# Early gathers for the second unit, and one more unit of a shared layer moved to the next stage

## The diff under test

GpSimd issues the gathers of unit 1 directly behind those of unit 0 in both stages, instead of in slot -1 behind the first unit's scales. The shared layer of unit 6 leaves the causal stage: its turned copy is kept in `hT[0]`, and the retention stage computes two shared layers. The first products of units 6 and 7 and the second product of unit 6 stand ahead of its slots, unit 7's first product in PSUM banks that are still free; the second product of unit 7 stands in slot 0 behind the first part of unit 0's feed-forward layer.

```diff
@@ -68,6 +68,7 @@
 AHEAD = 4
 GROUPS = ((0, 4), (4, 8), (8, 12), (12, 14), (14, 16))
 RANKED_WITH = {2: 0, 4: 1, 6: 2}
+LEFT = 2
 CHOSEN_WITH = {1: 0, 3: 1, 5: 2, 6: 3, 7: 4}
 SWAPPED = np.r_[1:9, 0]
 
@@ -1608,9 +1609,10 @@
             ranks_at = {g: ps[:, bank, o:o + 36] for g, bank, o in ((0, Y, 400), (1, Y, 400), (2, Y, 400), (3, 1, 0), (4, 2, 0))}
             v_at = ps[0:WI, F, 0:CB * D // 2]
             rows_of = lambda u: slice(u * CT, (u + 1) * CT)
+            hT_of_out = lambda u: hT[0 if u == NU - 2 else 1]
             slots = range(-1, NU + 2)
             real = lambda u: 0 <= u < NU
-            shared = lambda u: 0 <= u < NU - 1
+            shared = lambda u: 0 <= u < NU - LEFT
 
             @block.sync
             def _(sp):
@@ -1714,12 +1716,12 @@
                 def route_logits(u):
                     pe.wait_ge(hT_made[1], u + 1)
                     if u > 0:
-                        pe.wait_ge(mlp_taken, u)
+                        pe.wait_ge(mlp_taken, min(u, NU - LEFT))
                     if u in RANKED_WITH:
                         route.rank(pe, RANKED_WITH[u], ranks_at[RANKED_WITH[u]])
                     for j in range(CT):
                         for k in range(2):
-                            mm = pe.matmul(y_logits[:, j * 9:(j + 1) * 9], hT[1][:, k, j * TR:(j + 1) * TR],
+                            mm = pe.matmul(y_logits[:, j * 9:(j + 1) * 9], hT_of_out(u)[:, k, j * TR:(j + 1) * TR],
                                            tab["gate1"][:, k, :], start=(k == 0), stop=(k == 1))
                     mm.then_inc(logits_ps, 1)
 
@@ -1798,7 +1800,7 @@
             def _(act):
                 def turned_copy(n, u):
                     act.wait_ge(turned[n], u + 1)
-                    act.activation(hT[n][:, :, :], ps[0:DH, TB, :].rearrange("p (k n) -> p k n", k=2)[:, :, 0:CW],
+                    act.activation((hT_of_out(u) if n else hT[0])[:, :, :], ps[0:DH, TB, :].rearrange("p (k n) -> p k n", k=2)[:, :, 0:CW],
                                    ACT.Copy).then_inc(hT_made[n], 1)
 
                 def qk_copy(u, q):
@@ -1895,6 +1897,7 @@
                     pool.tensor_tensor(x, x, bc(maxes[j].unsqueeze(2), [WI, HEADS, L]), ALU.subtract).then_inc(centered, 1)
 
                 gather_unit(0)
+                gather_unit(1)
                 for s in slots:
                     b, e = s - 1, s + 1
                     if real(b):
@@ -1902,7 +1905,7 @@
                         center(b, 1)
                     if real(e):
                         scale_of(0, e)
-                    if real(s + 2):
+                    if real(s + 2) and s >= 0:
                         gather_unit(s + 2)
                     if real(b):
                         scale_of(1, b)
@@ -2038,7 +2041,7 @@
             o_ps, o_added, logits_ps, logits_taken = names("o_ps o_added logits_ps logits_taken")
             com_ps, com_made, com_out, com_taken = names("com_ps com_made com_out com_taken")
             last = NU - 1
-            com_hidden = big[1]
+            com_hidden = (big[1], big[0])
 
             X = [f[:, 0, :, :] for f in found]
             R = [A0[0], A0[1], A1[0]]
@@ -2062,6 +2065,7 @@
             nb4 = [small[0][0:TR, 48 + n * 2:50 + n * 2] for n in range(4)]
 
             QK, SO, TB, F, Y = 0, 2, 4, 5, 7
+            COM_BANKS = ((F, F + 1, F), (QK, QK + 1, SO))
             part = lambda bank, half, rows, cols: ps[0:rows, bank, half * HALF:half * HALF + cols]
             o_at = [part(SO, 1, 128, CW), part(SO + 1, 1, 128, CW), part(SO, 0, 128, CW)]
             y_at = ps[0:TR, Y, 0:CT * D].rearrange("p (t n) -> p t n", t=CT)
@@ -2152,20 +2156,24 @@
                     if h == 2:
                         mm.then_inc(pv_ps, 1)
 
-                def shared_layer():
+                def shared_first(i):
                     for q in range(3):
-                        if q == 2:
+                        if (i, q) == (0, 2):
                             pe.wait_ge(com_made, 1)
                         for n in (2 * q, 2 * q + 1):
                             for k in range(2):
-                                mm = pe.matmul(part(F + q % 2, n % 2, 128, CW), tab["com1"][:, k, n * 128:(n + 1) * 128], hT[1][:, k, :],
-                                               start=(k == 0), stop=(k == 1))
+                                mm = pe.matmul(part(COM_BANKS[i][q], n % 2, 128, CW), tab["com1"][:, k, n * 128:(n + 1) * 128],
+                                               hT[i][:, k, :], start=(k == 0), stop=(k == 1))
                         mm.then_inc(com_ps, 1)
-                    pe.wait_ge(com_made, 3)
+
+                def shared_second(i):
+                    pe.wait_ge(com_made, i * 3 + 3)
+                    if i:
+                        pe.wait_ge(com_taken, i)
                     for j in range(CT):
                         for k in range(FM):
                             o = k * CW + j * TR
-                            mm = pe.matmul(y_at[:, j, :], com_hidden[:, o:o + TR], tab["com2"][:, k, :], start=(k == 0), stop=(k == FM - 1))
+                            mm = pe.matmul(y_at[:, j, :], com_hidden[i][:, o:o + TR], tab["com2"][:, k, :], start=(k == 0), stop=(k == FM - 1))
                     mm.then_inc(com_out, 1)
 
                 def ffn_at(m):
@@ -2194,7 +2202,7 @@
                     elif u > 0:
                         pe.wait_ge(mlp_added, u)
                     else:
-                        pe.wait_ge(com_taken, 1)
+                        pe.wait_ge(com_taken, LEFT)
                     pe.wait_ge(hid_made, u * 2 + 2)
                     for j in range(CT):
                         for k in range(FM):
@@ -2261,7 +2269,9 @@
                                            tab["gate3"][:, k, :], start=(k == 0), stop=(k == 1))
                     mm.then_inc(logits_ps, 1)
 
-                shared_layer()
+                shared_first(0)
+                shared_first(1)
+                shared_second(0)
                 for s in slots:
                     f, b, t, p = s, s - 1, s - 2, s - 3
                     if real(b):
@@ -2278,6 +2288,8 @@
                         route_logits(p)
                     if real(f):
                         ffn_first(f, (0, 1))
+                    if f == 0:
+                        shared_second(1)
                     if real(t):
                         group_var(t)
                     if t == NU - 1:
@@ -2353,12 +2365,16 @@
                     act.wait_ge(v_ps, u + 1)
                     act.activation(v[u % 2], ps[0:TR, F:F + 2, 0:RH * RV], ACT.Copy).then_inc(v_made, 1)
 
-                for q in range(3):
-                    act.wait_ge(com_ps, q + 1)
+                def shared_gelu(i, q):
+                    act.wait_ge(com_ps, i * 3 + q + 1)
                     for n in (2 * q, 2 * q + 1):
-                        ins = act.activation(com_hidden[:, n * CW:(n + 1) * CW], part(F + q % 2, n % 2, 128, CW), ACT.Gelu,
+                        ins = act.activation(com_hidden[i][:, n * CW:(n + 1) * CW], part(COM_BANKS[i][q], n % 2, 128, CW), ACT.Gelu,
                                              bias=tab["bcom1"][:, n:n + 1])
                     ins.then_inc(com_made, 1)
+
+                for q in range(3):
+                    shared_gelu(0, q)
+                shared_gelu(1, 0)
                 for s in slots:
                     f, b, t, p, e = s, s - 1, s - 2, s - 3, s + 1
                     if real(b):
@@ -2371,6 +2387,9 @@
                         squares(t)
                     if real(e):
                         apply(0, e, X[e % 2], X[e % 2])
+                    if e == 0:
+                        shared_gelu(1, 1)
+                        shared_gelu(1, 2)
                     if real(f):
                         gelu(f, 0)
                         gelu(f, 1)
@@ -2530,6 +2550,11 @@
                     dve.wait_ge(logits_ps, u + 1)
                     dve.tensor_copy(logits[:, rows_of(u), 0:8], y_logits.rearrange("p (t n) -> p t n", t=CT)).then_inc(
                         logits_taken, 1)
+
+                def take_common(i):
+                    dve.wait_ge(com_out, i + 1)
+                    dve.tensor_tensor(common[:, rows_of(NU - LEFT + i), :], y_at, bc(tab["bcom2"][:, :].unsqueeze(1), [TR, CT, D]),
+                                      ALU.add).then_inc(com_taken, 1)
 
                 def rank_values(g):
                     route.take_rank(dve, g, ranks_at[g])
@@ -2566,10 +2591,8 @@
                         weigh(b, 0)
                     if real(e):
                         measure(1, e, X[e % 2])
-                    if e == 0:
-                        dve.wait_ge(com_out, 1)
-                        dve.tensor_tensor(common[:, rows_of(last), :], y_at, bc(tab["bcom2"][:, :].unsqueeze(1), [TR, CT, D]),
-                                          ALU.add).then_inc(com_taken, 1)
+                    if e < LEFT:
+                        take_common(e)
                     if real(b):
```

## What the kernel has to compute

```python
def _L1_attn_ref(x, W_attn, b_attn, W_proj, b_proj):   # causal, 12 heads
    ...
    att = jax.nn.softmax(jnp.where(causal, att, -jnp.inf), axis=-1)
    y = jnp.einsum('bhqk,bhkd->bhqd', att, v)
    return y.transpose(0, 2, 1, 3).reshape(B, T, C) @ W_proj + b_proj

def _L1_ffn_ref(x, Ws, bs, W1, b1, W2, b2):            # 9 experts, expert 0 is shared
    route_prob = jax.nn.softmax(xt @ Ws + bs, axis=-1)
    p = jnp.max(route_prob, axis=-1)
    routes = jnp.argmax(route_prob, axis=-1)
    h = jax.nn.gelu(jnp.einsum('td,edf->tef', xt, W1) + b1, approximate=False)
    out = jnp.einsum('tef,efd->ted', h, W2) + b2
    common = out[:, 0, :]
    ...
    final = jnp.where((routes == 0)[:, None], common * scaling, pe * sel + (1.0 - pe) * common)

h = _layernorm(h + _L1_attn_ref(h, ...))
h = _layernorm(h + _L1_ffn_ref(h, ...))
h = _layernorm(h + _L2_attn_ref(h, ...))   # no keys are left with 49 tokens an image: a bias
h = _layernorm(h + _L2_ffn_ref(h, ...))
h = _layernorm(h + _L3_attn_ref(h, ...))   # retention, 6 heads, group norm, gate
```

## Baseline

| what | value |
| --- | --- |
| median of 3 runs | 1124.54 us (1121.95 to 1125.17) |
| profiled execution | 1119.97 us, span 1118.2 us |
| mean granted TensorE clock | 0.913 of full speed |
| TensorE busy | 937.8 us (84%) |
| VectorE / ScalarE / GpSimd busy | 39% / 36% / 33% |
| causal attention stage, first gather to the last route table | about 378.6 to 604.7 us |
| retention stage, its first matmul | 694.1 us |

### Its profile

One profiled execution on the slowest core, in us unless ns is written; L12 is line 12 of the kernel. 1 busy time (PEld: TensorE's weight loads), 2 busy tenths in 40 slices (PEclk: granted clock), 3 DMA queues, 4 the chain that ended last, 5 costly groups with the idle time before them and its releaser, 6 DMA issues. The chain is left out here.

```text
span 1118.2 us, 25102 instructions
## 1 busy us (share of the span) xinstructions
PE 937.8 (84%) x8723; PEld 830.3 (74%) x8723; DVE 432.4 (39%) x1283; ACT 402.9 (36%) x1029; POOL 367.9 (33%) x594
## 2 busy tenths in 40 slices
PE   7973999999999378999985998689999999639983
PEld 6963898898988367888874897567777777428883
DVE  3665010110111234455445111246677866462222
ACT  1221343444444134555642442223444442113331
POOL 0436111111111243433211221244655544214653
PEclk9985999999999776999997999789999999659998
DMA  8742788788888250100002895000000000017883
GB/s 241 200 107 90 256 276 263 262 274 271 272 269 281 66 190 20 27 19 23 7 7 79 266 284 200 5 7 7 12 12 12 13 7 7 6 34 257 271 258 102
DMA packets 60237, 147.04 MB, mean 131 GB/s; under 512 B 15354, under 2 KB 35718, under 8 KB 54856
## 3 DMA queue, kind: packets, MB, share of 16 engines
q1 hardware_dynamic: 52504, 132.61, 37.0%
q0 software_dynamic: 6912, 13.06, 4.4%
q10 hardware_dynamic: 752, 0.43, 0.1%
HBM read 129.87 MB, written 16.20 MB: 131 GB/s over the span
## 5 line engine op out<-in xcount | busy, mean ns | idle before, releaser
L1097 PE MATMUL ps<-hid,wB 128*128 128x128 f32 x1216 | 146.4, 279 | 9.9 <-ACT hid L1150 9.8
L1097 PEld LDWEIGHTS ps<-hid,wB 128*128 128x128 f32 x1216 | 140.8, 194 | 15.8 <-ACT hid L1150 15.6
L1009 PE MATMUL ps<-xT,wA 128*128 128x128 f32 x712 | 94.8, 282 | 0.6 <-ACT xT L1143 0.5
L1009 PEld LDWEIGHTS ps<-xT,wA 128*128 128x128 f32 x712 | 90.5, 198 | 1.3 <-ACT xT L1143 0.9
L655 POOL COPY row_next<-row_of 128x1 int32 x50 | 9.1, 181 | 223.0 <-PE ps L1003 223.0
L1156 ACT ACTIVATE hid<-ps,bias 128x128 f32<-128x128 f32 x152 | 43.3, 368 | 100.3 <-PE ps L1097 100.3
L420 POOL DMA_INDIRECT xin<-h_rows,row_next x64 | 64.2, 1003 | 45.7 <-POOL row_next L655 37.8
L1150 ACT ACTIVATE hid<-ps,bias 128x128 f32<-128x128 f32 x152 | 43.4, 368 | 53.8 <-DMA bias<-e_d 42.8
L1194 DVE SCALAR_TENSOR_TENSOR zT<-ps,wC,zhi 64x128 f32<-64x128 f32 x38 | 13.0, 343 | 125.9 <-ACT zhi L1161 125.9
L1014 PE MATMUL ps<-xT,wA 64*128 64x128 f32 x712 | 60.9, 299 | 0.0
L1191 DVE COPY yo<-ps 128x192 f32<-128x192 f32 x38 | 13.6, 358 | 118.6 <-PE ps L1115 118.6
(11 more groups left out here) (348 smaller groups left out, 2095.3 us busy)
## 6 DMA issues: line engine op xcount, KB each, us to landing
wB<-e_b SPq DMA_DIRECT2D x38, 1024.0 KB, 5.6
wA<-e_a SPq DMA_DIRECT2D x36, 576.0 KB, 4.8
wB<-e_b SPq DMA_DIRECT2D x34, 576.0 KB, 5.2
wA<-e_a SPq DMA_DIRECT2D x39, 384.0 KB, 4.6
wC<-e_c SPq DMA_DIRECT2D x38, 224.5 KB
slots_out<-common SPq DMA_DIRECT2D x7, 768.0 KB, 5.7
slots_out<-yo SPq DMA_DIRECT2D x54, 96.0 KB, 4.8
h_rows<-H SPq DMA_DIRECT2D x24, 147.0 KB
```

Of the source, the lines that this page charges most:

```text
L1009: pe.matmul(out_of(m), w[:, m * 128:(m + 1) * 128], x[:, 0, :], start=(m < 2), stop=False, skip_group_check=True)
L1097: mm = pe.matmul(h2_at(m), w2[:, k, m * 128:(m + 1) * 128], hid[u][:, k, :], start=(k == 0 and m == 0), stop=(k == 3), skip_group_check=True)
```

## A guess before measuring

Both changed token stages were taken as bounded at their ends by latency, not by an engine. The terms 3.9 + 2.4 + 2.0 = 8.3 us, with some lost between, gave 1117.0 us, range 1112.5 to 1121.5.

## On the chip

Run time went down by 0.89%.

| | before | after |
| --- | --- | --- |
| median of 18 runs each | 1124.66 us (1116.98 to 1131.40) | 1114.35 us (1107.79 to 1123.03) |
| ratio, 95% interval | | 0.9911 [0.9888, 0.9934] |
| profiled execution | 1119.97 us, span 1118.2 us | 1107.79 us, span 1106.0 us |
| TensorE busy | 937.8 us (84%) | 929.1 us (84%) |
| mean granted TensorE clock | 0.913 | 0.912 |

What follows compares the result with a forecast made beforehand.

Steps and rivals of the forecast that it cites:

- The gathers close the wait at the causal stage's start: Start of the causal stage: early-issued second-unit gathers close TensorE's 4.70 us wait, first scale about 0.8 us later; 3.9 us off.
- Work taken out of the causal stage's end comes off: End of the causal stage: without eight hidden products of 2.81 us and the bias add, routing comes about 2.4 us earlier.
- The retention stage's start gains by the clock: Start of the retention stage: added products fill TensorE's waits and keep its clock up; about 2 us net off.

## Review

### Why the prediction was right, and where it was wrong

The main cause of the gain is the early issue of the second unit's gathers, in both stages. With the gathers alone moved, the kernel took 1112.92 us beside 1115.13 us for the whole change and 1127.56 us before, all on one chip (0.9884 [0.9831, 0.9936] and 0.9894 [0.9855, 0.9934] of the time before); with the shared layer alone moved, it took 0.9990 [0.9949, 1.0032] of the time before, on another chip. The forecast of 1117 us, 7.5 us below the time before, is near the measured median of 1114.35 partly by luck: it counted gains of 3.9, 2.4 and 2.0 us in three places, and the stretches of the two profiles show a gain of 7.8, a loss of 1.0 and a gain of 5.0. The misses partly cancel. What they share is TensorE's clock: the forecast reckoned with it in the retention stage alone and put it at nothing in both causal terms.

**The gathers close the wait at the causal stage's start: right, at half the size.** The forecast was 3.9 us, and the stretch from the first combine to the first residual add fell from 43.77 to 35.98 us, by 7.8. The wait closes as forecast: the second unit's transposes start 16.54 us behind the first combine (399.48 - 382.94) instead of 21.11: 4.6 us off, 0.7 more than was counted. That is net of the 0.7 us (0.8 forecast) by which GpSimd's first scale, behind four more issues, starts later: 3.54 us behind that combine instead of 2.87. What the term lacked altogether is the other 3.2 us, in the stretch from those transposes to the residual add: TensorE had stood still for 4.70 us, and its clock was 0.57 of full speed in the 10 us behind the wait; with the wait closed the same scores and products ran in 6 us at a clock of 1.00, and the second unit's 24 query and key rows took 4.25 us instead of 7.10. With the old gathers and products without a reader put into that wait of the kernel before, that stretch took 19.61 us in one trace, nearly the 19.44 of the change, where it had taken 22.66. So the clock, not the data, had held it.

**Work taken out of the causal stage's end comes off: wrong.** The forecast was 2.4 us less, because eight product rows of 2.81 us stood between two transposes of the last unit. The second transposes did come earlier, 11.77 us behind the seventh residual add (570.02 - 558.25) instead of 13.54. But the stage ended 1.0 us later (23.16 + 14.93 instead of 22.09 + 14.98 us). The removed products (the first layer of unit 6's shared expert, 24 rows in that slot) had kept TensorE at work while VectorE divided; without them the granted clock of that slot was 0.51 instead of 0.85, the attention products and the output product (2.88 us instead of 1.55) ran at the low level, and from the second transposes to the residual add it took 11.39 us instead of 8.55, more than the 1.8 us that had been won. With the products put back and their results unused, the last residual add came 22.10 us behind the seventh in one trace, as before the change, at a granted clock of 0.87. The same products, in the kernel with the gathers alone, gave 22.10 us in one trace and 22.92 in another, in which the clock was already low at the transposes ahead of them; without them three traces gave 23.16 to 23.18. The layer's second product and its bias add, which the forecast had also put in the way, changed nothing there when they were taken out: 14.93 us to the route table, beside 14.98.

**The retention stage's start gains by the clock: right in kind, 2.0 forecast and 5.0 measured.** The first unit's transposes start 14.53 us behind the stage's first product, 14.54 before: the added first layer fits into the wait, as forecast. From there to the first feed-forward add it took 14.12 us (717.00 - 702.88) instead of 19.15 (727.77 - 708.62), with a granted clock of 1.00 instead of 0.66. What was mis-sized is how much hangs on the gathers. The forecast took the move for the cause and the gathers for a help; alone, the gathers brought the stretch from the first product to the feed-forward add from 33.69 to 30.57 us, and the move alone lengthened it to 35.86. In the program's order for ScalarE the Gelu of the first unit stands behind the second unit's normalisation. With the move alone, and so with late gathers, that normalisation ran at 725.92 us, when the moved second product was done (725.35); TensorE stood still for 2.86 us, and the next 24 product rows took 7.03 us, where they take 4.11 with the whole change. The moved products kept the clock up here only where nothing else stopped TensorE.

Of TensorE's clock the Trainium skill (TensorE: Matmul & The Clock Gate, Part 1, What's actually happening) says that the throttled state is the default and that activity releases it. The traces agree: 0.57 and 0.66 of full speed behind the waits at the two starts, 1.00 in both places where the same work followed without one, and in the last causal slot 0.51 without the removed products and 0.87 with them put back.

In the causal stage the second unit's gathers were late for one more reason than their place in the program. Before, the last was issued at 393.61 us and its rows were used at 400.57, 6.0 us after the issue had ended, while weights for the next stage were loading and the DMA engines' busy share was about 1.0; after, the last was issued at 385.44 and its rows were used 1.7 us after the issue's end, before any of those loads and at a share of 0.17. An estimate from these rows: had the late gathers also landed in 1.7 us, the rows would have been there 4.3 us earlier, most of the 4.70 us for which TensorE stood still. The Trainium skill (DMA: Bandwidth & Descriptors, Queues, rings and completion order) states that each DMA engine alternates between the queues that have work for it; the two landing times agree with that, though no run took the weight loads away to show it or to show how much of the gain would have come without the early issue.

The profiles' other differences lie in code that was not touched: the expert stage between the two stages took 89.52 us in the profile before and 90.47 to 95.04 in the seven others. It hides 2.5 us of the gain in the one pair of profiles, and its spread shows how far two single profiles can be trusted.

### What to carry to other kernels

Issue the transfers of the second unit of a pipeline before the first unit's small dependent steps, and ahead of bulk loads that could come between; what this delayed here is the first unit's scale, by 0.7 us. When a stretch has waits on TensorE, price the work around a wait at the clock that it leaves behind: taking products out can lengthen a stretch, as the 1.1 us here show, and the time of a wait that is closed can come back more than one and a half times (7.8 us for 4.7). Before moving work into a wait, look which engine's order ends that wait; the layer moved alone, with the second unit's late gathers left standing, gained nothing here (0.9990 of the time before).

### What was not expected of the hardware

- Taking 24 product rows off TensorE lengthened a slot from 22.09 to 23.16 us, and putting them back without a reader brought it to 22.10.
- At the low clock a short dependent step took nearly twice as long: the eight product rows of the last unit's output projection took 1.55 us at a granted clock of 1.00 (kernel before) and 2.88 at 0.50 (after).
- Products that overfilled a wait still paid: 6.90 us of them in a wait of 4.70 put the transposes 1.37 us later and the residual add 1.68 us earlier (42.09 instead of 43.77).
